# Metaformer block on one core: the list of slots moved off GpSimd, and stages woven chunk by chunk

### What is the reference?

```
# N = 4096 tokens, C = 128 channels, 8 experts
x = x + relu(batchnorm(deform_conv(ln_c(x))))        # stage 0
t = t + moe_top2(ln_t(t))                            # stage 1: silu(x w1) * (x w3), then w2; H = 341
s = sigmoid(ln_c(x))
x = x + s * mask * weight + s                        # stage 2: mask is one row of 4096 values
t = t + (tokens + moe_top2_gelu(tokens))             # stage 3: tokens = ln_t(t), H = 128
x = x + linear_attention(ln_c(x))                    # stage 4
t = t + moe_dense(ln_t(t))                           # stage 5
x = x + vlad_conv(ln_c(x))                           # stage 6
t = t + moe_top2_gelu(ln_t(t))                       # stage 7: H = 512
# top2: logits, the two largest of 8, their softmax weights; each token's output is the weighted sum of its two experts
```

### What was edited?

- List of slots: GpSimd's 64 products per sparse layer are gone. A column's number is written as group, pair and odd part. ScalarE makes three products per group (two of half size, one of full size). TensorE adds six matmuls of the unweighted high marks per group, into three further parts of bank 7, ahead of the eight weighted ones of the group before. VectorE combines five parts instead of two at the end.
- The flags of the chosen experts are laid out by expert, so that the rank matmuls read them in one run of memory, and these matmuls are issued after the fourth chunk of row transposes instead of after the eighth.
- Stage 1's weighed sums and norm 2 are woven chunk by chunk on TensorE, ScalarE and VectorE. There VectorE weighs every second chunk instead of ScalarE.
- The sigmoids of stage 2 go to eight buffers, so ScalarE doesn't wait for VectorE between them. SyncE loads the mask's factor without the wait for stage 1.
- In norm 1 VectorE multiplies a chunk six steps behind the affine instead of four.
- In norms 5 and 7 the third mean isn't held back until the last chunk; the two variance banks are waited for singly.

```diff
-        "k_number": (np.arange(TILE)[:, None] + 1).astype(f),
+        "k_number": (np.arange(TILE)[:, None] + 1 + TILE * np.arange(2)[None, :]).astype(f),
...
+        def take_mean_off(pe, s, i):
+
+            x_ready(pe, s, i)
+            if i >= 4:
+                pe.wait_ge(normed, ln_count[s] + CREDIT + i - 3)
+            nc.tensor.matmul(ps[i % 4][:], centre[:], chunk(xT, i), start=True, stop=True).then_inc(centred, 1)
+
+        def variance_pe(pe, s, i):
+            base = ln_count[s]
+            if i < 2 and s == 5:
+                pe.wait_ge(*((q4.den_in, 2 * B), q4.divided.at(2 * B - 1))[i])
+            if i < 2 and s == 7:
+                pe.wait_ge(c6.o_sb, NCH - 1 + i)
+            pe.wait_ge(squared, base + i + 1)
+            if i >= 2:
+                pe.wait_ge(log_ready, base + i - 1)
+            nc.tensor.matmul(ps[4 + i % 2][:], mean[:], squares[:, i % 2], start=True, stop=True).then_inc(var_ready, 1)
+
+        def square_act(act, s, i):
+            act.wait_ge(centred, ln_count[s] + i + 1)
+            nc.scalar.activation(squares[:, i % 2], ps[i % 4][:], ACT.Square).then_inc(squared, 1)
+
+        def log_act(act, s, i):
+            act.wait_ge(var_ready, ln_count[s] + i + 1)
+            act.wait_ge(normed, ln_count[s] + i + 1)
+            nc.scalar.activation(rstd[:, i % 2], ps[4 + i % 2][:], ACT.Ln, bias=eps[:, s % 2:s % 2 + 1]).then_inc(log_ready, 1)
+
+        def exp_act(act, s, i):
+            act.wait_ge(log_ready, ln_count[s] + i + 1)
+            nc.scalar.activation(rstd[:, i % 2], rstd[:, i % 2], ACT.Exp, scale=-0.5).then_inc(rstd_ready, 1)
+
         def norm_pe(pe, s):
-            base = ln_count[s]
-
-            def take_mean_off(i):
-
-                x_ready(pe, s, NCH - 1 if i == 2 and s in (5, 7) else i)
-                if i >= 4:
-                    pe.wait_ge(normed, base + CREDIT + i - 3)
-                nc.tensor.matmul(ps[i % 4][:], centre[:], chunk(xT, i), start=True, stop=True).then_inc(centred, 1)
-
-            take_mean_off(0)
-            take_mean_off(1)
+            take_mean_off(pe, s, 0)
+            take_mean_off(pe, s, 1)
             for i in range(NCH):
                 if i + 2 < NCH:
-                    take_mean_off(i + 2)
-                pe.wait_ge(squared, base + i + 1)
-                if i >= 2:
-                    pe.wait_ge(log_ready, base + i - 1)
-                nc.tensor.matmul(ps[4 + i % 2][:], mean[:], squares[:, i % 2], start=True, stop=True).then_inc(var_ready, 1)
+                    take_mean_off(pe, s, i + 2)
+                variance_pe(pe, s, i)
                 if s in layer and i >= 2:
                     logits_pe(pe, layer[s], i - 2)
...
-        chosen = chosen_flat[:].rearrange("p (x e) -> p e x", e=E)
+        chosen = chosen_flat[:].rearrange("p (e x) -> p e x", e=E)
...
+            def flag(dst):
+                by_expert = [v.rearrange("p t e -> p e t") for v in (dst, wk)]
+                return nc.vector.tensor_tensor(by_expert[0], by_expert[1], lowest.unsqueeze(1).to_broadcast([TILE, E, nt]), ALU.is_equal)
+
...
-            step(nc.vector.tensor_tensor(first_pick, wk, each_expert(lowest, nt), ALU.is_equal))
+            step(flag(first_pick))
...
-            step(nc.vector.tensor_tensor(second_pick, wk, each_expert(lowest, nt), ALU.is_equal))
+            step(flag(second_pick))
...
             for i in range(NCH):
+                if i == 4:
+                    rank_pe(pe, m)
                 if i >= 4:
                     pe.wait_ge(*t_.rows_sb.at(m.r * NCH + i - 3))
...
             pe.wait_ge(*t_.chosen.at(m.r + 1))
-            for bank, counted in ((5, t_.ones_h), (4, t_.rank_h)):
-                mm = nc.tensor.matmul(ps[bank][:].rearrange("p (e x) -> p e x", e=E), counted[:], chosen, start=True, stop=True)
-            mm.then_inc(t_.ranked.sem, 1)
+            nc.tensor.matmul(ps[5][:], t_.ones_h[:], chosen_flat[:], start=True, stop=True)
+            nc.tensor.matmul(ps[4][:], t_.rank_h[:], chosen_flat[:], start=True, stop=True).then_inc(t_.ranked.sem, 1)
 
...
             for n in range(GROUPS):
                 act.wait_ge(*t_.marked.at(2 * (m.r * GROUPS + n) + 1))
-                nc.scalar.activation(t_.both[:, n % RING, :, 0, :], t_.high[:, n % RING], ACT.Copy, scale=t_.number[:, 0:1]).then_inc(t_.by_row.sem, 1)
-
-        def marks_pool(pool, m):
-
-            for n in range(GROUPS):
-                pool.wait_ge(*t_.marked.at(2 * (m.r * GROUPS + n) + 1))
-                for g_ in range(GROUP):
-                    ins = nc.gpsimd.tensor_scalar(t_.both[:, n % RING, g_, 1, :], t_.high[:, n % RING, g_, :], float(n * GROUP + g_), None, ALU.mult)
-                ins.then_inc(t_.by_column.sem, 1)
+                for odd in range(2):
+                    nc.scalar.activation(t_.pairs[:, n % RING, :, odd, 0, :], t_.high_pairs[:, n % RING, :, odd, :], ACT.Copy, scale=t_.number[:, odd:odd + 1])
+                nc.scalar.activation(t_.both[:, n % RING, :, 1, :], t_.high[:, n % RING], ACT.Copy, scale=float(n)).then_inc(t_.weighted.sem, 1)
 
         def list_pe(pe, m):
 
             for n in range(GROUPS):
                 pe.wait_ge(*t_.marked.at(2 * (m.r * GROUPS + n + 1)))
-                pe.wait_ge(*t_.by_row.at(m.r * GROUPS + n + 1))
-                pe.wait_ge(*t_.by_column.at(m.r * GROUPS + n + 1))
-                for g_ in range(GROUP):
-                    mm = nc.tensor.matmul(ps[7][:, 0:2 * NST], t_.low[:, n % RING, g_, :], t_.both[:, n % RING, g_].rearrange("p n q -> p (n q)"),
-                                          start=n == 0 and g_ == 0, stop=n == GROUPS - 1 and g_ == GROUP - 1)
-                mm.then_inc(t_.used.sem, 1)
+                if n:
+                    weighted_pe(pe, m, n - 1)
+                for g_ in range(2, GROUP):
+                    h = g_ // 2
+                    nc.tensor.matmul(ps[7][:, (h + 1) * NST:(h + 2) * NST], t_.low[:, n % RING, g_, :], t_.high[:, n % RING, g_, :],
+                                     start=n == 0 and g_ == 2, stop=False)
+            weighted_pe(pe, m, GROUPS - 1)
+
+        def weighted_pe(pe, m, n):
+            pe.wait_ge(*t_.weighted.at(m.r * GROUPS + n + 1))
+            for g_ in range(GROUP):
+                mm = nc.tensor.matmul(ps[7][:, 0:2 * NST], t_.low[:, n % RING, g_, :], t_.both[:, n % RING, g_].rearrange("p n q -> p (n q)"),
+                                      start=False, stop=n == GROUPS - 1 and g_ == GROUP - 1)
+            mm.then_inc(t_.used.sem, 1)
...
-            step(nc.vector.scalar_tensor_tensor(t_.listed_i[:], ps[7][:, NST:2 * NST], float(TILE), t_.listed[:], ALU.mult, ALU.add))
+            for n, weight_ in ((2, 2), (3, 4), (4, 6)):
+                step(nc.vector.scalar_tensor_tensor(t_.listed[:], ps[7][:, n * NST:(n + 1) * NST], float(weight_ * TILE), t_.listed[:], ALU.mult, ALU.add))
+            step(nc.vector.scalar_tensor_tensor(t_.listed_i[:], ps[7][:, NST:2 * NST], float(GROUP * TILE), t_.listed[:], ALU.mult, ALU.add))
...
+        def by_act(m, i):
+
+            return m.s == 7 or i % 2 == 0
+
+        def weighed(m, i):
+
+            return m.r * (NCH // 2) + sum(by_act(m, n) for n in range(i + 1))
 
...
+        def pair_dve(dve, m, i, step):
+            y0, y1 = (yin(m)[:, i % COMBINE_RING, k] for k in range(2))
+            if by_act(m, i):
+                dve.wait_ge(*t_.scaled0.at(weighed(m, i)))
+            else:
+                y_landed(dve, m, i)
+                step(nc.vector.tensor_tensor(y0, y0, weight[:, 3, i * TPC:(i + 1) * TPC].unsqueeze(2).to_broadcast([TILE, TPC, C]), ALU.mult))
+            dve.wait_ge(*t_.scaled1.at(m.r * NCH + i + 1))
+            nc.vector.tensor_tensor(y0, y0, y1, ALU.add).then_inc(t_.paired.sem, 1)
+
+        def add_sum_dve(dve, m, i):
+            dve.wait_ge(*t_.summed.at(m.r * NCH + i + 1))
+            nc.vector.tensor_tensor(chunk(xT, i), chunk(xT, i), ps[6 + i % 2][:], ALU.add).then_inc(added[m.s], 1)
...
+        def combine_norm_pe(pe, m):
+
+            for k in range(NCH + 1):
+                if k:
+                    take_mean_off(pe, m.s + 1, k - 1)
+                if k < NCH:
+                    turn_sum_pe(pe, m, k)
+                if k:
+                    variance_pe(pe, m.s + 1, k - 1)
+
+        def combine_norm_act(act, m):
+            nc.scalar.preload_act_table_set(LN_EXP)
+            for k in range(NCH + 2):
+                if k < NCH and by_act(m, k):
+                    weigh_act(act, m, k)
+                if k >= 2:
+                    log_act(act, m.s + 1, k - 2)
+                if 1 <= k <= NCH:
+                    square_act(act, m.s + 1, k - 1)
+                if k >= 2:
+                    exp_act(act, m.s + 1, k - 2)
+
+        def combine_norm_dve(dve, m, step):
+            for k in range(NCH + 3):
+                if 1 <= k <= NCH:
+                    add_sum_dve(dve, m, k - 1)
+                if k < NCH:
+                    pair_dve(dve, m, k, step)
```

(97 more changed lines are left out.)

### What did one profiled run look like?

The page is one execution under the profiler, slowest core; times in us unless marked ns, Lnnn a source line. Parts: engine busy times, 40 slices in busy tenths (PEclk is TensorE's granted clock), DMA queues, the critical chain, the costliest instruction groups (busy, mean ns, idle before and its releaser), DMA issues.

```text
span 1560.5 us, 19636 instructions
## 1 busy us (share of the span) xinstructions
PE 1182.3 (76%) x5219; PEld 727.7 (47%) x5219; DVE 811.1 (52%) x1951; ACT 717.6 (46%) x1532; POOL 662.1 (42%) x733
## 2 busy tenths in 40 slices
PE   6566677655744999966689978699997792599994
PEld 2455455434433776642334444344442352466663
DVE  2788777787563333334567735355544335343333
ACT  5444333334431444446334466555567262354543
POOL 4777777777037777750000001000001005777773
PEclk9686678666665999978799999799998995799996
DMA  8778788679010111146285400200001101011115
GB/s 215 236 227 261 231 267 267 206 233 285 23 54 14 52 50 50 49 127 207 59 173 145 100 0 1 79 30 0 0 0 67 55 1 54 24 50 51 52 51 168
DMA packets 118059, 164.48 MB, mean 105 GB/s; under 512 B 23764, under 2 KB 81256, under 8 KB 117485
## 3 DMA queue, kind: packets, MB, share of 16 engines
q0 software_dynamic: 32128, 93.24, 19.4%
q1 hardware_dynamic: 85551, 69.60, 16.3%
q10 hardware_dynamic: 288, 0.52, 0.1%
HBM read 143.68 MB, written 20.54 MB: 105 GB/s over the span
## 4 chain that ended last, share of the span: by engine, by line
PE 42%; POOL 18%; DVE 13%; DMA 10%; issue 10%; ACT 7%; SPq 1%; DVEq 0%; ACTq 0%; POOLq 0%
POOL arena L2290 7%; DVE spare L2020 5%; POOL arena_h L772 4%; DMA arena<-x_rows,sparse_index 4%; PE bank L821 4%; PE bank L1056 3%; PE bank L838 3%; PE bank L1066 3%; PE bank L1061 3%; POOL arena L945 3%; PE bank L603 3%; PE bank L597 3%; PE bank L229 3%; POOL y_rows L950 3%; PE bank L239 2%
## 5 line engine op out<-in xcount | busy, mean ns | idle before, releaser
L2290 POOL DMA_INDIRECT arena<-quad_table,index x256 | 250.5, 979 | 88.0 <-issue 73.7
L2020 DVE SCALAR_TENSOR_TENSOR spare<-arena,corner,spare 128x128 f32<-128x128 f32 x768 | 225.8, 348 | 74.3 <-ACT spare L1574 67.3
L821 PE MATMUL bank<-wbig,arena 128*128 x426 | 170.8, 510 | 0.0
L950 POOL DMA_INDIRECT y_rows<-scaled,sparse_index x142 | 144.1, 1015 | 57.9 <-issue 39.6
L945 POOL DMA_INDIRECT arena<-x_rows,sparse_index x142 | 138.0, 972 | 48.3 <-issue 35.0
L1470 PE MATMUL bank<-hid,deform_w 128*128 128x128 f32 x558 | 116.6, 396 | 42.8 <-ACT hid L1584 42.8
L838 PE MATMUL bank<-wbig,hid 128*128 (+1 forms) x994 | 134.7, 276 | 0.0
L772 POOL TENSOR_SCALAR arena_h<-arena_h 128x71 bf16<-128x71 bf16 x128 | 66.3, 534 | 157.9 <-DVE arena_h L758 153.1
L1470 PEld LDWEIGHTS bank<-hid,deform_w 128*128 128x128 f32 x558 | 108.6, 299 | 52.5 <-ACT hid L1584 52.5
L1574 ACT ACTIVATE spare<-arena,corner 128x128 f32<-128x128 f32 x256 | 85.2, 395 | 101.5 <-DMA arena<-quad_table,index 77.6
L1464 PE MATMUL bank<-ident,spare 128*128 128x128 f32 x279 | 57.5, 339 | 89.6 <-DVE spare L2020 89.5
(11 more groups left out here) (326 smaller groups left out, 2311.6 us busy)
## 6 DMA issues: line engine op xcount, KB each, us to landing
arena<-gates_dram SPq DMA_DIRECT2D x5, 2048.0 KB, 13.9
arena<-gates_dram SPq DMA_DIRECT2D x5, 1280.0 KB, 13.2
wbig<-_L_conv_embedding_inputs SPq DMA_DIRECT2D x16, 392.0 KB, 7.2
quad_table<-rowmaj SPq DMA_DIRECT2D x16, 256.0 KB, 4.8
arena<-quad_table,index POOLq DMA_INDIRECT x256, 3.8
x_rows<-rowmaj SPq DMA_DIRECT2D x16, 256.0 KB, 2.3
xpad<-y_rows SPq DMA_DIRECT2D x16, 256.0 KB, 3.9
flat<-y_rows SPq DMA_DIRECT2D x16, 256.0 KB, 4.0
```

What stands on the lines that cost most here:

```text
L821: mm = nc.tensor.matmul(ps[1 + 2 * part + j % 2][:, 0:wide], t_.x[:, j % 2], wbig[:, at], start=True, stop=True)
L950: nc.gpsimd.indirect_dma_start(out=m.y_rows, out_offset=row, in_=t_.y[:, j % SCATTER_RING], in_offset=None, bounds_check=2 * N - 1, oob_is ...
L2020: ins = nc.vector.scalar_tensor_tensor(dst, src, w, dst, ALU.mult, ALU.add)
L2290: nc.gpsimd.indirect_dma_start(out=quads(u, k), out_offset=None, in_=d.table[t // IT], in_offset=row).then_inc(d.gathered[u][k // 3], 16)
```

### How fast was the old version?

| what | value |
| --- | --- |
| median of three runs | 1558.66 us |
| profiled execution | 1562.35 us, its span 1560.5 us |
| busy: PE, DVE, ACT, POOL | 1182.3, 811.1, 717.6, 662.1 us |
| mean granted TensorE clock | 0.848 of full speed |
| share of GpSimd's list operations (line 772) in the chain that ended last | 4.2% of the span |

### What did the forecast say?

The prediction took chains through several engines, not one engine's total work, as the bound where the change acts: 34 + 4 + 6.5 + 2.5 + 2 + 3 = 52 us, so 1558.7 - 52 = 1506.7, predicted 1507 us, range 1493 to 1522.

### Did it help?

Faster: a run takes 3.8% less time than it did.

The changed kernel takes 1501.93 us, the median of four runs (1497.46 to 1504.58), against 1560.12 us for the kernel before in its four. The ratio is 0.9622 with a 95% interval of 0.959 to 0.9654: 3.8% faster, 58 us. The profiled execution took 1504.58 us, its span 1502.8 us. The forecast was 1507 us, with 52 us of gain and a range of 1493 to 1522 us, in which the measured time lies.

The account below looks back on a forecast made before the run.

Parts of the forecast that it names:

- the list of slots: Both sparse layers: without GpSimd's 64 products, VectorE sets about 2.1 us a group, 20 us with tail; 17 us off per layer, 34 in all.
- The counter-case: List matmuls don't overlap, 0.32 us each, 36 us as before; woven loop at 5.55 us per chunk; about 1568 us; slower 0.01.
- Flags and rank matmuls: Sparse layers: rank matmuls with contiguous input and placed earlier give 2 us per layer, 4 us in all.
- Weave of the sums with norm 2: Row sums and the norm after them, serial before, woven at about 3.1 us per chunk: 6.5 us gained.
- Eight sigmoid buffers: At the sigmoids, ScalarE finishes early and hides a table load and the first squares: 2.5 us gained.
- VectorE's lag of six in norm 1: In the first norm, the lag breaks a loop of 5.55 us per chunk: 2 us gained.
- Norms 5 and 7 on single banks: Norms that start on single banks gain 1.5 us each, 3 us in all.

### Why the prediction held, and where its terms were off

The main cause of the 58 us is the list of slots in the two sparse layers. With the new list alone in the kernel before, the time fell from 1561.97 to 1518.65 us; with the old list put back in the changed kernel it rose to 1543.11 us, 41 us above the changed one. The forecast of 52 us, of which 34 from the list, had the order of the parts right; by stretches of the traces, cut at the same events, the parts came out as follows. The counter-case that the prediction set against itself, 1568 us, wanted matmuls of 0.32 us that don't overlap and 5.55 us per chunk where sums and norm are woven; eight such matmuls took 1.13 us together, and a woven chunk 3.2 us.

**The list, forecast 34 us, measured 42.5 us from first mark to first step on the listed sums in both layers (37.70 to 15.95 us and 37.71 to 16.98 us), and 41 to 43 us in time.** The mechanism was right: for each of eight groups VectorE writes two tiles of marks (high, 568 elements, and low, 1024), GpSimd's 64 products with the high marks set the end of the list, and without them VectorE's marks do. This term was mis-sized. The prediction added VectorE's two durations, 0.75 + 1.26 us, and some wait, to 2.1 us per group, and took 3 us for the tail; the old list it counted from GpSimd's first product, 36.8 us, and not from the first mark, 37.7 us. The marks last 0.74 and 1.22 us, but consecutive ones overlap by about 0.08 us each, as the timeline of the changed kernel shows (start us, us, what):

```profile
449.62 0.75 DVE L776 TENSOR_TENSOR arena_h<-sparse_count_h,sparse_slot 128x568 bf16<-128x568 bf16 x1
450.29 1.22 DVE L777 TENSOR_TENSOR arena_h<-sparse_count_h,sparse_slot 128x1024 bf16<-128x1024 bf16 x1
...
451.43 0.74 DVE L776 TENSOR_TENSOR arena_h<-sparse_count_h,sparse_slot 128x568 bf16<-128x568 bf16 x1
```

A group costs 1.80 us, eight 14.4 us, and the tail 1.6 us in stage 1 and 2.6 us in stage 7. The Trainium skill, "VectorE: DVE Perf Modes", section "The DRAIN you can't avoid", lets a next operation start before its forerunner has drained when nothing holds it; the trace agrees, with a start 0.67 us after that of an operation of 0.75 us.

The kernel before shows what GpSimd's products cost there. One group in the chain that ended last, and two later pieces (start us, us, what):

```profile
457.34 1.12 POOL arena_h L772
458.52 0.40 POOL arena_h L772
458.98 0.40 POOL arena_h L772
...
461.30 0.83 POOL arena_h L772
462.20 1.12 POOL arena_h L772
...
474.49 1.47 POOL arena_h L772 x4
...
484.41 1.47 POOL arena_h L772 x4
```

Six of eight products start 0.46 us apart; the two that meet VectorE's marks (from 461.13 us) take 0.83 and 1.12 us of the chain, so a group costs 4.86 us, about 3.7 us of GpSimd's own and 1.15 us of waiting beside VectorE. From the 33rd product of each list on they start 0.385 us apart. Why is not shown, and it isn't VectorE, which sat idle beside most of the products 0.46 us apart too. In the last groups, with VectorE's marks done, eight take 3.1 us. So even without VectorE beside them the 64 products would have taken about 27 us (an estimate: 32 at 0.46 us and 32 at 0.385 us).

The waiting can go the other way as well: with one GpSimd product of 568 elements per group in place of ScalarE's, VectorE's high mark took 1.20 instead of 0.74 us, the list 20.4 instead of 16 us, and the kernel 1510.81 us. The small products didn't do that: beside them the high mark took 0.75 to 0.79 us. The Trainium skill, "SBUF — State Buffer", section "Who interferes with whom", has VectorE operations with two SBUF inputs and GpSimd operations that read SBUF block each other; the trace agrees as far as the high mark and the small products lengthen, while the low mark, also with two inputs, stayed at 1.21 us beside the large product.

**Flags and rank matmuls, forecast 4 us, measured 5.0 us between the traces.** The two matmuls that rank the picks read the flags in one run of memory and come earlier. With flags and matmuls as before in the changed kernel, the way from the norm's last product to the first mark grew by 4.5 us in the two layers together. The two matmuls fell from 1.81 us to 0.62 us in stage 1 and 1.05 us in stage 7, a VectorE product with the flags fell from 1.07 to 0.70 us, which the forecast hadn't named, and the wait for a transfer of the rows left the chain, all of which outweighs flags of 0.63 instead of 0.43 us. About 0.8 of the 5.0 us is not the change's: the norm's last eight logit matmuls took 1.07 instead of 1.89 us in stage 1, and they did so too in the kernel that had only the new list.

**Weave of the sums with norm 2, forecast 6.5 us, measured 7.0 us** from the start of the last scatter's transfer to the sigmoids' table; with the weave undone that was 8.75 us longer and the kernel took 1511.31 us. The prediction gave 28.0 us from the first transposition to the table, at 3.1 us per chunk and a short tail, and the trace has 27.97 us (35.08 us before): from the first transposition at 665.07 us to the last variance at 690.51 us there are 25.4 us, 3.2 us for each of eight.

**Eight sigmoid buffers, forecast 2.5 us, measured 4.0 us.** With two buffers, at 1504.80 us, the table load of 1.28 us, a square of 0.60 us and a first variance matmul of 2.09 us stood in the chain again, 4.0 us in all; only the table and the squares had been counted.

**VectorE's lag of six in norm 1, forecast 2 us, measured 1.2 us.** Two kernels with the old lag of four and six with the new one say it more sharply: from the norm's first product to its last they take 16.87 us in the two and 15.54 or 15.55 us in the six, so the lag gives 1.3 us. The rest of the stretch, above all the first three means (4.23 to 5.49 us), varies by more than that between kernels with the same code there. The lap of 5.55 us in the chain is gone, and TensorE takes its place: chunks follow each other at 2.6 to 2.8 us (mean 0.96, variance 0.86, logits 0.79), so the ending moves little.

**Norms 5 and 7 on single banks, forecast 3 us, measured 0.9 and -0.1 us.** This step failed: it took the hold on TensorE's banks for the wait that ends last. The chain before has the third mean in norm 5, at 970.73 us, the one after has ScalarE's table load there:

```profile
970.73 1.13 PE bank L229 x2
```

```profile
932.14 1.04 ACT arena L1811 x2
933.20 0.29 ACT L267
933.49 1.00 issue
934.49 0.61 ACT squares L241
```

The means could run early, but no square starts before ScalarE has finished the stage and loaded its table (1.28 us, from 933.20 us; before from 968.70 us), and in norm 7 a load of 1.03 us stands at 1227.21 us as it stood at 1263.39 us before. This was not undone by itself, but the kernel with only the new list, which has the old norms, takes 22.24 us for norm 7 as before, and all six with the new norms take 22.30 to 22.31 us; from stage 4's last sums over keys to the first scale of stage 5 the two groups take 26.38 to 26.39 us and 25.49 us, the same 0.9 us apart.

The errors of the small terms cancel (+1.0, +0.5, +1.5, -0.8, -2.2 us), which is luck. Three more VectorE steps on the listed sums, which the forecast left out, cost about 1.5 us in both layers together, unchanged stages about 1.3 us, and the list's 8.5 us leave the 6 us by which the gain passed the forecast.

### What carries over to other kernels?

When a slow engine leaves a ring of buffers, size the new stage from start-to-start times of the engine that takes over: for back-to-back operations these are shorter than the sum of durations, here 1.80 against 2.0 us. Moving products off GpSimd can pay twice where VectorE works beside it: its small products took 0.83 and 1.12 instead of 0.40 us beside VectorE's marks, and a large one lengthened VectorE's high mark from 0.74 to 1.20 us. Before a wait on banks is relaxed, see what the engine after it waits for: here a table load of ScalarE stood behind it and took most of the gain.

### What did the hardware show that was not expected?

VectorE's mark of 568 elements took 1.20 us instead of 0.74 us with a GpSimd instruction beside it, while the mark of 1024 elements stayed at 1.21 us. GpSimd's instruction is recorded beside both; that it waits during the larger mark and then holds up the smaller one fits this, but no run shows it alone. On GpSimd 568 elements cost 2.22 us in one instruction beside VectorE's marks, and in eight 3.1 us with VectorE idle and up to 4.9 us beside its marks.

TensorE's granted clock in the list stretches (window; us, busy us of PE, PEld, DVE, ACT, POOL, granted clock, DMA share, GB/s), after and then before, mattered little:

```profile
449.60:465.60 16.00, 8.48 (x112) 7.26 (x112) 14.49 (x17) 12.17 (x24) 0.00 (x0) 0.79 0.03 9
1264.40:1281.40 17.00, 11.91 (x112) 10.42 (x112) 14.46 (x17) 12.16 (x24) 0.00 (x0) 0.50 0.02 6
```

```profile
452.60:490.20 37.60, 8.82 (x64) 6.77 (x64) 15.24 (x16) 6.24 (x8) 33.13 (x64) 0.50 0.00 0
```

In stage 7 the clock was at 0.50 of full speed, the lower level of 1.2 GHz, throughout. In stage 1 the 0.79 is a mean of both levels: eight matmuls took 1.13 us at 455.16 us and 0.68 us from 456.95 us on. The list of stage 7 took 1 us more, since VectorE is busy for 14.5 us in both and only the matmuls after its last mark are in the chain (2.45 against 1.41 us).
